# A routed expert layer: the shared units' down products in banks of their own, four rooms for h, first pairs turned a slot later, and register loads in other blocks

### What does this kernel compute?

```python
def swiglu(x, wg, wu, wd):                      # I = 128, ALPHA = 7
    g = clip(x @ wg.T, -ALPHA, ALPHA)
    u = clip(x @ wu.T, -ALPHA, ALPHA)
    return (silu(g) * u) @ wd.T

scores = sqrt(softplus(flat @ router_w.T))      # E = 32 experts
_, idx = top_k(scores + expert_bias, 4)
topv   = take_along_axis(scores, idx); topv /= topv.sum() + 1e-20
out = sum over experts e of probs[:, e] * swiglu(flat, expert e)
out = out + swiglu(flat, shared expert)
x = layernorm(x + out)
```

### What was edited?

The shared units' down products go to banks 0, 1, 6 and 7 instead of 6 and 7 in turn, and h of units 2 and 3 goes to room of its own. The first shared units' clips and products are written ahead of the loop, `shared_down_mm` and `shared_rows` move to other slots, and ScalarE does the four shared silus ahead of the loop. Blocks of rows for pairs 2 and 3 are turned a slot later, and their pairs staged a slot later. In slots 0 to 6 VectorE does the low part of the rows and the staging ahead of the clip. Registers are loaded for 20 pairs (in two calls, of 16 and 4 pairs) in or ahead of the first slots, and for the last 12 at pair 20. `shares()` moves behind the loop.

```diff
+        LATE = 4
         def turned_in(slot):
-            pairs = [p for p in range(PAIRS) if slot == (p + 1 if p >= 2 else p + 2)]
+            pairs = [p for p in range(PAIRS) if slot == (p + 1 if p >= LATE else p + 2)]
...
         def staged_in(slot):
-            return [p for p in range(PAIRS) if slot == (p + 2 if p >= 2 else p + 3)]
+            return [p for p in range(PAIRS) if slot == (p + 2 if p >= LATE else p + 3)]
...
-        SHARED_GU = (4, 5, 6, 7)
+        SHARED_GU, SHARED_DN = (4, 5, 6, 7), (0, 1, 6, 7)
+        DOWN_IN, SUMMED_IN = {0: 0, 1: 1, 2: 2, 4: 3}, {1: 0, 2: 1, 4: 2, 6: 3}
+        def hh_of(u):
+            return rings[:, (16 + (u - 2) * 2) * P:(18 + (u - 2) * 2) * P] if 2 <= u < SHARED else hh[:, u % 2, :]
+        MOST = 20
...
 TensorE
             def shared_down_mm(u):
                 pe.wait_ge(hh_ready, u + 1)
-                if u >= 2:
-                    pe.wait_ge(shared_ready, u - 1)
-                else:
-                    pe.wait_ge(clipped, u + 3)
+                if u == 0:
+                    pe.wait_ge(listed_ready, 1)
+                elif u == 1:
+                    pe.wait_ge(te_loaded, 2)
+                else:
+                    pe.wait_ge(clipped, u + 1)
                 for i in range(2):
-                    mm = pe.matmul(bank[DN[u % 2]][:, i * D:(i + 1) * D], hh[:, u % 2, i * P:(i + 1) * P],
+                    mm = pe.matmul(bank[SHARED_DN[u]][:, i * D:(i + 1) * D], hh_of(u)[:, i * P:(i + 1) * P],
...
             for s in range(LAST_SLOT):
                 pair = s - SHARED
-                if pair == 0:
+                if s == 2:
                     pe.wait_ge(te_loaded, 2)
-                if 0 <= pair < PAIRS and pair % BLOCK == 0:
-                    step_values(pair)
+                    step_values(0, MOST - 4)
+                    step_values(MOST - 4, 4)
+                if pair == MOST:
+                    step_values(MOST, PAIRS - MOST)
...
-                if 0 <= s - 1 < SHARED:
-                    shared_down_mm(s - 1)
+                if s in DOWN_IN:
+                    shared_down_mm(DOWN_IN[s])
...
 VectorE
+            def load_first_rows(pair, n):
+                _, values = nc.values_load_multi_w_load_instructions(
+                    r_row[0:1, 2 * pair:2 * (pair + n)], engines=[mybir.EngineType.DVE], min_val=0, max_val=ROWS,
...
             def stage(u):
...
-                if pair % 8 == 0:
...
+                if pair == MOST:
+                    load_first_rows(MOST, PAIRS - MOST)
...
             step_rows()
+            gate_times_up(0)
+            clip(2)
+            gate_times_up(1)
+            clip(3)
             for s in range(LAST_SLOT):
-                if 2 <= s < UNITS:
+                early = s <= LATE + 2
+                if early:
+                    for b in turned_in(s - 1):
+                        low_rows(b)
+                    for pair in staged_in(s):
+                        stage(SHARED + pair)
+                if SHARED <= s < UNITS:
                     clip(s)
-                for b in turned_in(s - 1):
-                    low_rows(b)
+                if not early:
+                    for b in turned_in(s - 1):
+                        low_rows(b)
                 if SHARED < s <= UNITS:
                     low_h_of(s - 1)
-                if s < UNITS:
+                if s < 2:
+                    gate_times_up(s + 2)
+                elif SHARED <= s < UNITS:
                     gate_times_up(s)
-                for pair in staged_in(s):
-                    stage(SHARED + pair)
-                if 0 <= s - 2 < SHARED:
-                    shared_rows(s - 2)
+                if not early:
+                    for pair in staged_in(s):
+                        stage(SHARED + pair)
+                if s in SUMMED_IN:
+                    shared_rows(SUMMED_IN[s])
+                if s == 1:
+                    chosen_scores(0)
+                    dve.wait_ge(te_loaded, 2)
+                    load_first_rows(0, 4)
+                if s == SHARED:
+                    load_first_rows(4, MOST - 4)
                 for b in turned_back_in(s):
                     if b % 2 == 0:
                         take_back(b)
-                if s == 1:
-                    chosen_scores(0)
-                if s == SHARED + 20:
-                    shares()
+            shares()
...
 ScalarE
+            for u in range(SHARED):
+                silu(u)
+            act.wait_ge(te_loaded, 2)
+            step_values(0, MOST - 4)
+            step_values(MOST - 4, 4)
             for s in range(LAST_SLOT):
                 done = s - 3 - SHARED
-                if done == 0:
-                    act.wait_ge(te_loaded, 2)
-                if 0 <= done < PAIRS and done % BLOCK == 0:
-                    step_values(done)
+                if done == MOST:
+                    step_values(MOST, PAIRS - MOST)
...
-                if s < UNITS:
+                if SHARED <= s < UNITS:
                     silu(s)
```

More of the change, by code:

```diff
@@ L683, in turn_h @@
                     pe.wait_ge(ht_ready, u - SHARED - 1)
+                else:
+                    pe.wait_ge(shared_ready, u - SHARED + 1)
                 for i in range(2):
@@ L765, in _, with step_values @@
             experts_of = {}
-            BLOCK = 8
-            def step_values(pair):
+            def step_values(pair, n):
                 _, values = nc.values_load_multi_w_load_instructions(
-                    w_row[0:1, 2 * pair:2 * (pair + BLOCK)], engines=[mybir.EngineType.PE],
+                    w_row[0:1, 2 * pair:2 * (pair + n)], engines=[mybir.EngineType.PE],
                     min_val=0, max_val=(E - 1) * WE,
                     skip_runtime_bounds_check_because="the experts' numbers were bounded where they were counted")
-                for i in range(BLOCK):
+                for i in range(n):
                     experts_of[pair + i] = values[2 * i:2 * i + 2]
@@ L1088, in _ @@
             first_rows = {}
+            def load_first_rows(pair, n):
+                _, values = nc.values_load_multi_w_load_instructions(
+                    r_row[0:1, 2 * pair:2 * (pair + n)], engines=[mybir.EngineType.DVE], min_val=0, max_val=ROWS,
+                    skip_runtime_bounds_check_because="the rows were bounded where they were counted")
+                for i in range(2 * n):
+                    first_rows[2 * pair + i] = values[i]
             def stage(u):
@@ L1093, in stage @@
                 if pair == 0:
-                    dve.wait_ge(te_loaded, 2)
                     dve.wait_ge(pad_ready, 1)
-                if pair % 8 == 0:
[L1097 to L1101, removed]
+                if pair == MOST:
+                    load_first_rows(MOST, PAIRS - MOST)
                 dve.wait_ge(xt_ready, twos_needed(pair))
@@ L1111, in clip @@
                 dve.wait_ge(gu_done, u + 1)
+                if 2 <= u < SHARED + 2:
+                    dve.wait_ge(hh_ready, u - 1)
                 source, most = (bank[SHARED_GU[u]], ALPHA) if u < SHARED else (bank[GU[u % 2]], ALPHA * UP)
@@ L1116, in gate_times_up @@
                 dve.wait_ge(silu_ready, u + 1)
-                if 2 <= u < SHARED + 2:
-                    dve.wait_ge(dn_done, u - 1)
-                dve.tensor_tensor(hh[:, u % 2, :].rearrange("p (i n) -> p i n", i=2),
+                if SHARED <= u < SHARED + 2:
+                    dve.wait_ge(dn_done, u - SHARED + 1)
+                dve.tensor_tensor(hh_of(u).rearrange("p (i n) -> p i n", i=2),
                                   sg[:, u % 2, :].rearrange("p (i n) -> p i n", i=2), halves_of(u)[1], ALU.mult).then_inc(hh_ready, 1)
@@ L1132, in shared_rows @@
                     dve.wait_ge(x1_stored, 16 * (T + 1))
-                dve.scalar_tensor_tensor(out=rows, in0=bank[DN[u % 2]][:, :].rearrange("p (i d) -> p i d", d=D),
+                dve.scalar_tensor_tensor(out=rows, in0=bank[SHARED_DN[u]][:, :].rearrange("p (i d) -> p i d", d=D),
                                          scalar=1.0, in1=rows, op0=ALU.mult, op1=ALU.add).then_inc(shared_ready, 1)
@@ L1435, in high_h_of @@
             def high_h_of(u):
-                if u >= SHARED + 3:
-                    act.wait_ge(dn_done, u - 2)
+                act.wait_ge(dn_done, max(u - 2, SHARED))
                 act.wait_ge(hturned, u - SHARED + 1)
@@ L1455, in _, with step_values @@
             rows_of = {}
-            BLOCK = 8
-            def step_values(pair):
+            def step_values(pair, n):
                 _, rows = nc.values_load_multi_w_load_instructions(
-                    r_row[0:1, 2 * pair:2 * (pair + BLOCK)], engines=[mybir.EngineType.Activation], min_val=0, max_val=ROWS,
+                    r_row[0:1, 2 * pair:2 * (pair + n)], engines=[mybir.EngineType.Activation], min_val=0, max_val=ROWS,
                     skip_runtime_bounds_check_because="the rows were bounded where they were counted")
-                for i in range(BLOCK):
```

(9 more changed lines are left out.)

### What does the profiler show before the change?

One profiled execution on the slowest core, in us unless ns is written; L12 is line 12 of the kernel. 1 busy time (PEld: TensorE's weight loads), 2 busy tenths in 40 slices (PEclk: granted clock), 3 DMA queues, 4 the chain that ended last, 5 costly groups with the idle time before them and its releaser, 6 DMA issues.

```text
span 264.5 us, 5115 instructions
## 1 busy us (share of the span) xinstructions
PE 188.0 (71%) x1464; PEld 147.3 (56%) x1464; DVE 189.5 (72%) x505; ACT 139.0 (53%) x337; POOL 79.6 (30%) x90
## 2 busy tenths in 40 slices
PE   0499990999998469755889989989989997100000
PEld 0235440478897357643778989869968995000000
DVE  2986777748879888986399789968876773105972
ACT  2688856727577623042136657654564566305563
POOL 0000005000001000017777773000745775725331
PEclk9999998569999957975699999999999999755555
DMA  7947654625555810003334330000221222349512
GB/s 189 340 188 205 187 156 153 189 65 144 179 156 159 292 68 0 0 4 99 99 103 112 105 105 20 4 4 2 79 83 68 94 93 72 113 137 354 189 59 99
DMA packets 17016, 31.54 MB, mean 119 GB/s; under 512 B 2528, under 2 KB 10080, under 8 KB 16992
## 3 DMA queue, kind: packets, MB, share of 16 engines
q1 hardware_dynamic: 13920, 22.84, 27.9%
q0 software_dynamic: 3072, 8.39, 10.0%
HBM read 24.93 MB, written 6.29 MB: 118 GB/s over the span
## 4 chain that ended last, share of the span: by engine, by line
PE 46%; DVE 24%; DMA 10%; ACT 8%; issue 7%; POOL 3%; SPq 1%; ACTq 0%; POOLq 0%; DVEq 0%
PE bank L519 22%; DMA front<-in_experts 6%; DVE w_lo L823 5%; PE bank L589 4%; PE bank L575 3%; PE bank L640 3%; PE bank L630 3%; PE bank L554 2%; PE bank L665 2%; PE bank L685 2%; DMA middle<-in_expand 2%; ACT w_hi L1281 2%; DMA w_hi<-choice_rows 1%; DVE rings L1113 1%; POOL choice_rows L485 1%
## 5 line engine op out<-in xcount | busy, mean ns | idle before, releaser
L823 DVE SCALAR_TENSOR_TENSOR w_lo<-front,w_hi 128x768 f16<-128x768 f32 x32 | 32.5, 1026 | 8.0 <-ACT w_hi L1281 8.0
L1281 ACT ACTIVATE w_hi<-front 128x768 f16<-128x768 f32 x32 | 26.8, 837 | 9.4 <-DMA front<-in_experts 9.2
L1113 DVE TENSOR_SCALAR rings<-bank 128x512 f32<-128x512 f32 x36 | 24.7, 688 | 9.3 <-PE bank L519 9.0
L1439 ACT ACTIVATE rings<-bank 128x256 f16<-128x256 f32 x32 | 12.3, 384 | 29.8 <-PE bank L685 29.7
L1444 ACT ACTIVATE middle<-bank 128x256 f32 x64 | 24.4, 381 | 4.5 <-ACT middle L1444 4.5
L519 PE MATMUL bank<-rings,w_hi 128*128 128x128 f16 x256 | 25.9, 219 | 0.4 <-ACT middle L1444 0.3
L485 POOL DMA_INDIRECT choice_rows<-logit_work,home x16 | 15.7, 983 | 34.1 <-DVE logit_work L1141 30.1
L519 PE MATMUL bank<-w_hi,oh 128*128 x128 | 23.7, 273 | 2.9 <-DVE rings L1113 2.0
L519 PE MATMUL bank<-rings,w_lo 128*128 128x128 f16 x128 | 23.7, 219 | 0.0
L519 PE MATMUL bank<-w_hi,logit_work 128*128 x128 | 23.6, 273 | 0.1
L460 POOL DMA_INDIRECT logit_work<-x_rows,token x16 | 16.0, 999 | 24.7 <-DVE token L1073 20.1
(11 more groups left out here) (188 smaller groups left out, 491.1 us busy)
## 6 DMA issues: line engine op xcount, KB each, us to landing
front<-in_experts SPq DMA_DIRECT2D x32, 384.0 KB, 3.5
w_hi<-choice_rows SPq DMA_DIRECT2D x8, 512.0 KB, 7.4
front<-in_x SPq DMA_DIRECT2D x2, 512.0 KB, 4.9
x_rows<-z_sb SPq DMA_DIRECT2D x8, 128.0 KB, 3.0
out<-front SPq DMA_DIRECT2D x8, 128.0 KB, 1.7
cst<-in_consts SPq DMA_DIRECT2D x1, 740.5 KB, 8.4
middle<-in_expand SPq DMA_DIRECT2D x1, 576.0 KB, 5.5
middle<-in_expand SPq DMA_DIRECT2D x1, 512.0 KB, 7.0
```

What stands on the lines that cost most here:

```text
L823: dve.scalar_tensor_tensor(out=w_lo[:, cols], in0=w_in[:, e % RING, :], scalar=UP, in1=w_hi[:, cols], op0=ALU.mult, op1=ALU.subtract).then ...
L1113: dve.tensor_scalar(gu[:, u % 2, :], source[:, :], most, -most, ALU.min, ALU.max).then_inc(clipped, 1)
L1281: act.activation(w_hi[:, e * WE:(e + 1) * WE], w_in[:, e % RING, :], ACT.Copy, scale=UP).then_inc(whi_ready, 1)
L1439: act.activation(hTs[:, u % 3, 0, :], bank[HT[u % 2]][:, 0:2 * P], ACT.Copy).then_inc(hth_ready, 1)
```

### What were the times without the change?

| what | value |
|---|---|
| median of three runs | 265.38 us |
| the profiled execution | 266.42 us, its span 264.5 us |
| TensorE matmul busy | 188.0 us (71%) |
| VectorE busy | 189.5 us (72%) |
| ScalarE busy | 139.0 us (53%) |
| chain that ended last | PE 46%, DVE 24%, DMA 10%, ACT 8%, issue 7% |
| mean granted TensorE clock | 0.861 of full speed |

### What happened to the run time?

Change in run time: -1.7%.

The changed kernel takes 260.7 us (median of four runs, 260.35 to 261.48) against 265.28 us before: a ratio of 0.9833, with a 95% interval of 0.9808 to 0.9859. By the ratio that is 4.4 us less (the two medians lie 4.6 us apart), and the forecast was 3.2 us less (262.2 us, range 260.3 to 264.6).

The account below looks back on a forecast made before the run. It took TensorE's slots in the expert loop as the bound, VectorE close behind, both waiting in turn before the first pairs. 0.8 + 1.3 + 0.4 + 0.7 = 3.2 us off 265.4 gave 262.2 us, within 260.3 to 264.6.

Parts of the forecast that it names:

- The stops: Expert loop: 2.6 us of register issue at pairs 8, 16 and 24 goes, about 1.3 us stays at pair 20.
- The 0.4 us for the other engines: Loop: register stops also stand in VectorE's and ScalarE's order at other slots, not fully priced by the chain; 0.4 us added.
- The shares: Loop: they take 0.76 us ahead of a clip; behind the loop they fall into the last rows' wait, saving 0.7 us.
- The start: First pairs: down products and second pair start earlier, but most of that is lost; 0.8 us kept.
- the 2 us put on the load: First gate-up's slot: VectorE's register load for 16 pairs takes about 2 us, with the third pair's staging behind it.
- The source of the start: First pairs: room and banks start down products some 2.4 us earlier; staging ahead of the clip, second pair perhaps 4 us.
- The forecast way to a slower kernel: VectorE's 16-pair load and crowded sixth slot delay third and fourth pairs 3 us more, giving 266.3 us; slower: chance 0.08.

### Why was the prediction right, and which term was mis-sized?

**The direction and the two places were right.** The forecast was 3.2 us off 265.4, the sum of an earlier start and of register stops and shares taken out of the loop. Measured are 4.4 us (ratio 0.9833, 0.9808 to 0.9859). A pair is counted here by the start of its gate-up product, in microseconds from the end of the routing. In the two traces 2.03 us are won by the eighth pair and 2.37 us between the eighth and the last. The parts add: at the last pair, the trace of the kernel with the start alone changed is 1.98 us ahead of the kernel before, that with the register loads alone changed 1.82 us, and the step that the shares lengthened is 0.68 us shorter, 4.48 us together against 4.40. The times agree only roughly: these two kernels took 262.84 and 262.92 us, 2.35 and 2.27 less than the 265.19 us of the kernel before, and their intervals are over 1 us wide.

**The stops were sized well in sum.** The forecast took 2.6 us of issue off for pairs 8, 16 and 24, put 1.3 us back for the stop at pair 20, and added 0.4 for VectorE's and ScalarE's stops at other slots: 1.7 us. With the register loads alone changed, the time from the eighth pair to the last fell from 67.00 to 65.30 us: 1.70. That the sum fits so closely is in part luck. The three stops had made the steps from pair to pair about 1.0, 1.2 and 1.0 us longer (3.2, not 2.6), and the new one makes its step 1.6 us longer (not 1.3). By the traces TensorE's own loads are most of this: it stood idle 0.81, 1.17 and 0.88 us ahead of pairs 8, 16 and 24, and stands idle 1.48 us ahead of pair 20 now. No run loads one engine's registers alone. The 0.4 us for the other engines has nothing of its own to show. VectorE, in spite of 1.22 us of issue for its load, had staged pair 20 by 181.30 us of the trace, before TensorE's matmuls ahead of that pair ended at 181.46; and ScalarE's load for pairs 8 to 15, 0.71 us of issue before the change, lengthened no step, as those around it are 2.63 and 2.64 us.

**The shares were sized well.** The forecast was 0.7 us. The step that follows them went from 3.33 to 2.65 us, and put back into the loop they made it 3.46 us again. The median of that run, 260.84 us, is too wide in its interval to show so little by itself.

**The start was mis-sized, 0.8 us forecast and 2.0 measured.** The forecast had the second pair begin 4 us earlier and then lose most of that, above all to VectorE's register load for 16 pairs in the slot of the first gate-up. The second pair came 5.28 us earlier (11.93 against 17.21 us), and 2.03 us of it were left at the eighth. So most of the lead was lost, as forecast, but not four fifths of it: 4 us less the 2 us put on the load would have left 2, and the forecast named no row for the rest that it took off. Nor is the load the price of the lead. It is there (1.15 us of issue ahead of the third pair's rows), but another wait stands behind it: with the loads as before, for eight pairs at a time, the second pair was 5.96 us ahead and the eighth came no earlier (30.96 us, against 30.86), since TensorE then waited for gathered rows, 0.30, 0.74 and 0.75 us at a time. And with the loads changed alone the old start was not delayed at all (32.77 us at the eighth pair, against 32.89).

**The source of the start was partly misread.** The forecast credited staging ahead of the clip with the second pair's earlier start. With the turning slots and the order put back as they were and the rest of the change kept, the second pair is indeed 2.4 us later than in the changed kernel, but the eighth is not (30.36 against 30.86), and the kernel took 260.55 us. So what is kept of the start comes from the shared units' work being done earlier: the first down product starts 1.39 us behind the end of the routing instead of 3.88, as TensorE's idle ahead of it fell from 3.24 to 0.77 us. Banks, room for h, new slots, and the shared clips and silus ahead of the loop were not tried one by one. Nor was TensorE's clock held: before, it was granted at 0.50 until 129 us, and after, at 1.00 from 123 on. A shared product took 2.04 us at the one and 1.03 us at the other, so some of the 2.0 us may be the earlier clock; how much is not shown.

**The later turning slot and the order belong together, and as a pair they bring nothing that the times show.** The later slot without the order made the kernel slower than before (266.08 us, ratio 1.0045), because each pair's staging then waits for the clip of the pair before; the order without the later slot took 261.6 us; neither, 260.55 us; both, 260.7 us.

**The forecast way to a slower kernel did not happen.** It feared the third and fourth pairs 3 us later than reckoned. Their two steps did grow, from 1.97 and 2.94 us to 3.80 and 3.76, 2.65 us together. But this came off a lead of 5.28 us, so both still start earlier than before, by 3.5 and 2.6 us.

The main cause of the measured 4.4 us is thus twofold: 2.0 us from the shared units' work starting earlier, its first down product 2.5 us sooner behind the routing, and 2.4 us from the loop, where three register stops became one (1.7 us) and the shares went behind the loop (0.7 us).

### What carries over to other kernels?

A register load that stops an engine inside a software pipeline can cost its issue time again at each block; here it paid to load more at once while the pipeline was still filling, where other waits hid it. Before you charge a new stop with the loss of a lead, look for what would stop the engine next: here the gathers stood right behind it. When a work item is moved to a later slot, check what its consumer still has ahead of it in program order on each engine: here a slot less of lookahead was free within the noise with one order and cost over 5 us with the other.

### What did the runs show of the hardware?

TensorE's idle time for a register load grew with the number of registers: 16 of them left 0.81, 1.17 and 0.88 us ahead of a gate-up, and 24 left 1.48 us. On VectorE it did not follow the number alone. Ahead of the first pairs, 32 registers left 1.15 us of issue, behind a sum that ran from 129.45 to 130.13, and 16 had left 1.17 us before the change. That the 32 were loaded in part while the sum ran is argued from these rows, not shown.

A shared product's four matmuls took 2.04 us at a granted TensorE clock of 0.50 and 1.03 us at 1.00. The tables of stretches, before and then after (columns as above):

```profile
121.00:125.00 4.00, 2.90 (x8) 2.06 (x8) 1.70 (x5) 1.04 (x3) 3.08 (x4) 0.50 0.37 108
125.00:129.00 4.00, 3.92 (x13) 3.45 (x14) 1.13 (x3) 1.11 (x3) 3.09 (x4) 0.50 0.38 111
```

```profile
117.00:121.00 4.00, 3.23 (x10) 2.20 (x9) 3.19 (x10) 0.84 (x3) 2.97 (x3) 0.50 0.20 59
121.00:125.00 4.00, 3.26 (x16) 2.09 (x14) 3.03 (x6) 0.90 (x2) 2.94 (x4) 0.78 0.35 107
125.00:129.00 4.00, 2.58 (x20) 2.32 (x21) 3.04 (x7) 0.63 (x3) 2.93 (x4) 1.00 0.35 100
```

Before, TensorE had stood idle for 3.24 us ahead of the first product, and the granted clock was 0.50 (1.2 GHz) until 129, with matmuls in 3.92 of the 4 us from 125 on; the first two products took 2.04 and 2.05 us. After, two products ran back to back from 118.50, the clock rose to 1.00 (2.4 GHz) in the next stretch, and the third product took 1.03 us. The 0.78 of that stretch is a mean: its first 2 us had 0.55 and its last 2 us 1.00. The Trainium skill, page "TensorE: Matmul & The Clock Gate", section "What's actually happening", says that a clock gate has the array run at one of two rates, full or half; the 0.50 and 1.00 of these rows agree.

A gather's row is not its landing. In the kernel with the start alone, the gather whose row began at 128.34 and took 0.95 us released TensorE only at 131.07, 2.73 us after its start. The Trainium skill, page "Perfetto Trace Analysis", section "DMA Instruction — SWDGE (GPSIMD)", says that the profiler ends such an instruction when its descriptors are made and not when the data has moved; the trace agrees. The gathers follow each other every 1.26 us, so that the 256 rows gathered for each of the first 16 pairs take 2.52 us of GpSimd against a pair's step of 2.64 us. That leaves the lead of the start little room to grow past them.
